# Multiplications of constants in TensorE's waits, in both routings and ahead of the second layer

### What does this kernel compute?

```python
xn = _layernorm(x)
x = x + L0_gnn(xn) + L0_mix(xn)            # attention over a mask, linear attention
xn = _layernorm(x)                         # first routing:
mixed = xn @ wqkv.T                        #   logits, 24 columns
# softmax(q k^T) v, top 2 of 8 experts per token, then per expert
#   silu(a) * g @ w2[e].T   with   a, g = split(x_rep @ w1[e].T)      (F = 352)
x = x + L0_ffn(xn)
xn = _layernorm(x)                         # second layer
x = x + L1_gnn(xn) + L1_mix(xn)
xn = _layernorm(x)                         # second routing:
aff = xn @ centroids.T                     #   logits, 8 columns; argmax over experts
# per expert: relu(h @ w1[e] + b1[e]) @ w2[e] + b2[e]                 (F = 512)
x = x + L1_ffn(xn)
```

### What does the change do?

A helper multiplies a 128x128 f16 identity with 384 f16 columns of a constant into a bank that holds nothing that is still needed, n times. It is called in thirteen places, two of them in the helper that lists rows, 151 matmuls in all; the one ahead of the second layer first waits for `x2_done`. The loop over the last two blocks of the second routing is written out.

```diff
--- before.py
+++ after.py
@@ -966,6 +966,10 @@
                                             xn[:, b, (4 * i + k) * P:(4 * i + k + 1) * P], ident)
                     last.then_inc(tp_ready, 1)
 
+            def keep_busy(n, to):
+                for _ in range(n):
+                    pe.matmul(bank[to][:, 0:N], id16, iota, start=True, stop=True)
+
             def logits(base, W, n, b):
 
                 pe.wait_ge(t_evicted, base + 2 * b + 2)
@@ -1156,8 +1160,11 @@
                     if b == 1:
                         pe.wait_ge(x1_done, NB)
                     logits(T_LN2, wqkv, 3 * NE, b - 1)
+            keep_busy(12, 4)
             turn_block(T_LN2, NB, NB - 1)
+            keep_busy(4, 6)
             logits(T_LN2, wqkv, 3 * NE, NB - 1)
+            keep_busy(34, 6)
 
             def rank_rows(R):
 
@@ -1170,9 +1177,12 @@
                     last = pe.matmul(bank[2][:, 120:128], ones16, A16[:, a, :], start=(a == 0), stop=(a == NB - 1))
                 last.then_inc(R.ranked, 1)
 
-            def list_rows(R, turns, of):
-
+            def list_rows(R, turns, of, spare):
+
+                keep_busy(3, spare)
                 for e in range(turns):
+                    if e:
+                        keep_busy(1, spare)
                     pe.wait_ge(R.slots, e + 1 if turns == NE else min(e, 1) + 1)
                     for b in range(NB):
                         last = pe.matmul(bank[3 if e == 0 else 4][:, e:e + 1], of(b, e), token[:, b:b + 1],
@@ -1230,7 +1240,8 @@
                     last.then_inc(S.dn_used, 1)
 
             rank_rows(R0)
-            list_rows(R0, NE, lambda b, e: slot[:, b, e, :])
+            list_rows(R0, NE, lambda b, e: slot[:, b, e, :], 6)
+            keep_busy(4, 6)
 
             def up_arrived0(e):
                 return lambda j: pe.wait_ge(quarter_in[j], 16 * e + 16)
@@ -1318,6 +1330,8 @@
             def arr(g):
                 return lambda r: 16 * (CH_L1 // 8 + g + 1)
 
+            pe.wait_ge(x2_done, 1)
+            keep_busy(11, 7)
             turn_block(T_LN3, 2 * NB, 0)
             for b in range(NB):
                 pe.wait_ge(t_evicted, T_LN3 + 2 * b + 2)
@@ -1399,14 +1413,18 @@
             pe.wait_ge(zf_done, 2)
             logits(T_FE, cent, NE, 0)
             fc_block(2, 1)
-            for b in range(1, NB):
-                turn_block(T_FE, 3 * NB, b)
-                logits(T_FE, cent, NE, b)
+            turn_block(T_FE, 3 * NB, 1)
+            logits(T_FE, cent, NE, 1)
+            keep_busy(30, 3)
+            turn_block(T_FE, 3 * NB, 2)
+            keep_busy(4, 7)
+            logits(T_FE, cent, NE, 2)
+            keep_busy(6, 7)
             rank_rows(R1)
             def pair_slots(b, i):
                 return hslot[:, b, 2 * i:2 * i + 2, :].rearrange("p e n -> p (e n)")
 
-            list_rows(R1, PAIRS, pair_slots)
+            list_rows(R1, PAIRS, pair_slots, 7)
             for n in range(DIRECT):
                 for b in range(NB):
                     last = pe.matmul(bank[5 + n][:, b * P:(b + 1) * P], pair_slots(b, PAIRS - DIRECT + n), id16,
@@ -1466,7 +1484,9 @@
                                                  skip_group_check=True)
                         last.then_inc(M1s.dn_used, 1)
 
+            keep_busy(18, 7)
             turn_pair_rows(0)
+            keep_busy(8, 7)
             for i in range(PAIRS):
                 up_pair(i)
                 if i:
```

### What does the profiler show before the change?

One profiled execution on the slowest core, in us unless ns is written; L12 is line 12 of the kernel. 1 busy time (PEld: TensorE's weight loads), 2 busy tenths in 40 slices (PEclk: granted clock), 3 DMA queues, 4 the chain that ended last, 5 costly groups with the idle time before them and its releaser, 6 DMA issues.

```text
span 1100.8 us, 9903 instructions
## 1 busy us (share of the span) xinstructions
PE 1006.9 (91%) x3368; PEld 542.8 (49%) x3368; DVE 356.8 (32%) x988; ACT 201.8 (18%) x415; POOL 321.5 (29%) x247
## 2 busy tenths in 40 slices
PE   3999999999999989999949999659999999976977
PEld 2555555555555435544535655324444565443322
DVE  3232572056000067602150011061120255674203
ACT  2114221111111128700021111111110111012310
POOL 3487887888788810000000000010000000001210
PEclk9999999999999999999969999969999999995998
DMA  9956535653544630021348888632432116455993
GB/s 213 251 103 134 148 100 134 145 104 81 146 100 97 186 128 2 1 96 57 128 162 264 324 327 320 251 138 72 166 103 95 39 58 242 161 190 211 411 338 129
DMA packets 64428, 174.84 MB, mean 159 GB/s; under 512 B 22801, under 2 KB 23409, under 8 KB 64257
## 3 DMA queue, kind: packets, MB, share of 16 engines
q1 hardware_dynamic: 39856, 148.13, 41.4%
q0 software_dynamic: 20960, 15.63, 8.2%
q10 hardware_dynamic: 3568, 10.54, 2.4%
HBM read 161.79 MB, written 12.47 MB: 158 GB/s over the span
## 4 chain that ended last, share of the span: by engine, by line
PE 47%; POOL 22%; DMA 14%; issue 8%; DVE 6%; ACT 1%; SPq 1%; DVEq 0%; POOLq 0%; ACTq 0%
PE bank L1008 11%; PE bank L984 10%; PE bank L1204 7%; POOL n_lo L536 7%; POOL n_hi L536 7%; POOL w_hi L536 4%; POOL w_lo L536 4%; PE bank L997 4%; DMA Y<-in_b 3%; PE bank L1229 3%; DMA n_hi<-G 3%; DMA n_hi<-count,ridx 2%; PE bank L1096 2%; PE bank L1344 1%; DMA Y<-xs,idx 1%
## 5 line engine op out<-in xcount | busy, mean ns | idle before, releaser
L997 PE MATMUL bank<-xnT,ring 128*128 128x384 f32 x896 | 292.0, 486 | 2.9 <-ACT xnT L693 1.3
L997 PEld LDWEIGHTS bank<-xnT,ring 128*128 128x128 f32 x896 | 170.0, 190 | 121.9 <-ACT Y L712 1.6
L589 POOL DMA_INDIRECT Y<-xs,idx x10 | 10.4, 1044 | 524.3 <-DVE idx L1775 439.5
L536 POOL DMA_INDIRECT n_hi<-count,ridx x48 | 83.2, 1734 | 19.2 <-issue 13.7
L536 POOL DMA_INDIRECT n_lo<-count,ridx x48 | 82.2, 1713 | 17.6 <-issue 14.0
L1008 PE MATMUL bank<-ring,Y 128*128 128x512 f32 x192 | 83.6, 594 | 0.0
L1008 PE MATMUL bank<-ring,xnT 128*128 128x512 f32 x192 | 82.7, 592 | 0.0
L997 PE MATMUL bank<-Y,ring 128*128 x256 | 82.7, 486 | 0.0
L1204 PE MATMUL bank<-ring,Y 128*128 128x352 f32 x256 | 79.3, 469 | 0.7 <-issue 0.7
L984 PE MATMUL bank<-ring,Y 128*128 128x512 f32 x160 | 70.0, 593 | 0.0
L712 ACT ACTIVATE Y<-bank,sbias,scale 128x384 f32 (+1 forms) x48 | 32.2, 671 | 205.6 <-PE bank L997 205.6
(11 more groups left out here) (290 smaller groups left out, 1085.3 us busy)
## 6 DMA issues: line engine op xcount, KB each, us to landing
ring<-in_stream SPq DMA_DIRECT2D x144, 512.0 KB, 3.9
ring<-in_up SPq DMA_DIRECT2D x32, 704.0 KB, 5.6
Y<-in_stream SPq DMA_DIRECT2D x18, 512.0 KB, 11.1
G<-in_stream SPq DMA_DIRECT2D x16, 512.0 KB, 9.4
ring<-in_dn SPq DMA_DIRECT2D x7, 1024.0 KB, 5.9
rows<-keys SPq DMA_DIRECT2D x10, 512.0 KB, 5.7
ys<-Y ACTq DMA_DIRECT2D x10, 512.0 KB, 7.2
xnT<-in_stream SPq DMA_DIRECT2D x6, 512.0 KB, 10.7
```

Source lines behind the costliest of these rows:

```text
L536: pool.indirect_dma_start(table, bass.IndirectOffsetOnAxis(ap=at[:, e:e + 1], axis=0), what[:, e:e + 1], None, **how).then_inc(done, 16)
L589: pool.indirect_dma_start(dst, None, src, bass.IndirectOffsetOnAxis(ap=idx[:, col:col + 1], axis=0))\
L997: last = pe.matmul(bank[to][:, 0:N], ring[:, r, k * P:(k + 1) * P], rhs(k), start=(k == 0), stop=(k == KB - 1))
```

### How long did it take before?

| what | before |
|---|---|
| time, median of 3 (lowest to highest) | 1101.73 us (1097.52 to 1103.39) |
| the profiled execution: time, span | 1102.75 us, 1100.8 us |
| TensorE busy (matmul), mean granted clock | 1006.9 us (91%), 0.958 |
| VectorE, ScalarE, GpSimd busy | 356.8, 201.8, 321.5 us |
| TensorE's wait ahead of the ranking, first routing | 6.48 us |
| wait ahead of the last transposes, ranking, gathered rows, second routing | 5.53, 1.57, 3.24 us |
| wait ahead of the second layer | 20.69 us |
| from x2 of the first block to its normalised rows | 723.65 to 727.4 us |
| first 16, next 16 matmuls of the second layer | 9.06, 7.03 us |
| logits of one block: middle block, last block, first routing | 1.86, 3.61 us |
| transposes of one block: second block, first block of the second layer | 1.04, 1.97 us |
| matmul of 6 x 128 columns in f16, second routing | 0.80 us |

### What did the forecast say?

TensorE was taken to leave its waits on VectorE chains and gathers at half clock, slowing the chain that sets the end; savings of 5.4, 2.5 and 3.1 us sum to 11.0 us, giving 1091.0 us, range 1086.0 to 1098.0.

### Did it help?

The edit saved 0.84% of the run time.

| | before | changed |
|---|---|---|
| time, median (lowest to highest), 4 runs each | 1102.56 us (1097.52 to 1105.29) | 1093.23 us (1088.65 to 1095.67) |
| ratio of the times, 95% interval | | 0.9916 (0.9892 to 0.9941) |
| the profiled execution: time, span | 1102.75, 1100.8 us | 1095.67, 1093.7 us |
| TensorE busy, mean granted clock | 1006.9 us, 0.958 | 1024.6 us, 0.978 |

The kernel became faster by 0.84%, some 9.3 us. TensorE is busy for 17.7 us more and yet the program ends sooner.

The account below looks back on a forecast made before the run.

Parts of the forecast that it names:

- That the gains add up along one chain: First routing 5.4 us, second layer 2.5 and second routing 3.1 were summed as 11.0 us off the path.
- One extra matmul 0.16 us, the 34 ahead of the first ranking 5.4 us: Estimated at full clock from f32 matmul spacing; the 34 would fit inside the 6.5 us wait ahead of ranking.
- First routing, 5.4 us forecast: Routing 0 path savings: logits 1.8 us, transposes and ranking about 1.1, first up product 2.45; 5.4 us together.
- the 1.1 us for transposes and ranking: In the first routing, transposes and ranking together would take about 1.1 us less.
- Second layer, 2.5 us forecast: At the second layer's start, first 16 matmuls fall from 9.06 to about 7.0 us; with the transposes 2.5 us.
- Second routing up to the ranking, forecast 3.1 us with the ranking itself: Routing 1, up to the gather: transposes 0.9 us, logits 1.9, ranking 0.3, together 3.1 us that stay.
- take no time from the path if the clock holds: The extra matmuls placed before waits cost the path nothing, provided the clock holds.
- the opposing way that the prediction named: In either routing, 34 fillers at 0.32 us take 10.9 us, overrunning by 4 us; about 1110 us; slower given 0.05.
- That what is gained behind the last gather is lost to the weights: Second routing: gathered rows' transposes and up product give 2.7 us more, counted as lost to waiting for weights.

### Why was the prediction right, and which of its steps missed?

The forecast was 1091.0 us in a range of 1086 to 1098, 11.0 us less than before; measured were 1093.23 us, 9.3 us less than the 1102.56 of before (ratio 0.9916, 0.9892 to 0.9941).

**The main cause.** Real matmuls on the chain that sets the end ran at 2.4 GHz instead of 1.2 GHz, because 384-column matmuls ran in the waits ahead of them. Shown: the last logits of the first routing fell from 3.61 to 1.97 us and its first up product from 11.91 to 9.71 us; with the same 151 extra matmuls cut to 8 columns the kernel took 1101.27 us against 1101.24 (ratio 0.9993), with the last logits at 3.61 us and the first up product at 12.55 us. The Trainium skill, page "TensorE: Matmul & The Clock Gate", section "Part 1: The HAM clock gate", says that "the default state is throttled, and activity releases the throttle". The traces agree in these two stretches: a granted clock of 0.50 over 16 idle us ahead of the second layer before the change, and 1.00 over the 19 us of unbroken work from 1011 us on in the changed kernel.

**That the gains add up along one chain: right.** Kept in one place alone, the extra matmuls of the first routing gave a ratio of 0.9946, those ahead of the second layer 0.9969, those of the second routing 0.9970. By these times the three come to 12.7 us, against 9.3 us for all together; the intervals are too wide to tell the two apart. Over eight profiles, four with and four without the wide matmuls in each place, the distances up to the second expert's up product, over the start of the second layer, and up to the second ranking shrank by 3.9 us (46.0 to 42.1), 2.9 us (13.0 to 10.1) and 2.05 us (24.0 to 22.0), 8.8 us together.

**One extra matmul 0.16 us, the 34 ahead of the first ranking 5.4 us: right.** The estimate halved the spacing of an f32 matmul of the same width; the f16 ones ran at 0.167 us each and the 34 took 5.69 us, inside their wait. At 2.4 GHz this is about one clock cycle per column, against two for f32 (16 matmuls of 384 columns in 5.16 us); the rows don't say that these two are passes.

**First routing, 5.4 us forecast, 4.2 measured in the two traces.** The first up product gave 2.2 us (11.91 to 9.71), the logits 1.64 (3.61 to 1.97, forecast 1.8). The term that was mis-sized is the 1.1 us for transposes and ranking. In the trace of before the last block's transposes still ran at full clock (1.09 us), so there was nothing to gain there, and the short ranking matmuls gave 0.02 us. (In three other profiles without wide matmuls there these transposes took 1.92, 1.62 and 1.51 us, so this part varies.) The gathered rows' transposes shrank from 1.97 to 1.30 us, but began 0.25 us later after the ranking than before, behind four matmuls that ran at half clock.

**Second layer, 2.5 us forecast, 2.76 measured.** The first 16 matmuls fell from 9.06 to 7.13 us, and the transposes with the wait behind them from 2.66 to 1.82. The eleven extra matmuls ahead of them never stood in the way: 3.34 us, and 3.70 us in the kernel that had only them, in a wait of 3.74.

**Second routing up to the ranking, forecast 3.1 us with the ranking itself, measured 1.63.** The sum took it that the extra matmuls "take no time from the path if the clock holds", and here the condition failed. In the changed kernel the clock fell at 980 us, while the 30 ahead of the last transposes ran; they took 6.71 instead of 5.0 us, and the transposes started 0.87 us late, which all but cancelled what they gained (1.97 to 1.04 us). The logits gave 1.63 us of the forecast 1.9, the ranking's own matmuls 0.01 us of 0.3. Of three profiles with 30 matmuls in this wait, the transposes were late in two; in the third the clock stayed at full, the 30 took 5.04 us, and the gain up to the ranking was 2.46 us, as it was with 22 in their place. This is the opposing way that the prediction named, extra matmuls at half clock that overrun their wait, but by 0.87 us here and 0.25 us behind the first routing's lists instead of by 4 us in either routing; the 34 kept the full clock.

**That what is gained behind the last gather is lost to the weights: right.** Behind the ranking the second pair's product gained 2.26 us in the two traces (it began 18.40 and now 16.14 us after it), where 2.7 were forecast, and the last group of matmuls only 0.30. The place where it is lost is the next load of weights: in six profiles whose chain passes it, it was released 19.3 to 20.1 us after the ranking with the 18 and 8 extra matmuls behind the second routing's lists (13 and 8 in one of them), and 22.0 to 23.0 us after it without. It landed 36.0 to 36.3 us after the ranking with them and 35.8 to 36.3 us without. With these 26 alone left out the first pair took 5.39 us again, and the distance from the ranking to the last group was 92.87 us, not longer than the 93.85 with them. Over the eight profiles this distance is 93.4 us with and 93.5 without, though single ones go from 92.1 to 94.7. The loads there run at a DMA share of 1.03 and 411 GB/s for 19 us. By times it isn't settled: the ratio was 0.9933 (0.9913 to 0.9953) without the 26 and 0.9916 (0.9892 to 0.9941) with them.

**The sum.** 4.2 + 2.76 + 1.63 + 0.30 (what is left behind the ranking) - 0.3 (the gather back into x, which took that much longer in this trace) is 8.6 us in the two traces; by times it is 9.3.

What stays open is what a better count would give. Fewer in three waits (22 instead of 30, 13 instead of 18, 2 instead of 4) took 1094.92 us, ratio 0.9921, no different from the changed kernel; in its profile the clock did not fall where the surplus had cost 0.87 us, so that cost wasn't tried under equal conditions.

### What carries over to other kernels?

Where a short burst of matmuls on the critical chain follows an idle stretch, compare it with the same burst in mid-stream: 3.61 against 1.86 us is the clock, and discarded wide matmuls in the wait can buy it back, if they fit the wait at the clock that they get. Size them for the wait at the slower of the two rates where the trace shows the clock falling, since a surplus stands ahead of ready work in the same queue; here 30 of them held the transposes up by some 0.87 us in two profiles of three. Put none where the next wait ends on saturated DMA: there the 26 took 1.8 us off the first pair's product, and the load of weights behind it landed no sooner.

### What did the runs show of the hardware that was not expected?

The clock fell while TensorE was busy without a gap. In the changed kernel the stretch from 980 to 984 us has 4.00 us busy and a granted clock of 0.57; before it lay logits of 8 columns and 0.74 us of idle time, and before these full block rows. The kernel with the wide matmuls of the second routing alone showed the same:

```profile
982.00:984.00 2.00, 2.00 (x12) 1.49 (x12) 1.83 (x6) 0.00 (x0) 0.00 (x0) 0.61 0.17 70
984.00:986.00 2.00, 2.00 (x9) 0.92 (x8) 1.93 (x4) 0.00 (x0) 0.00 (x0) 0.54 0.00 0
```

In the kernel without the 18 and 8 behind the second routing's lists, the same instructions at the same distances from each other as in the changed kernel (within 0.02 us) kept 1.00:

```profile
978.00:980.00 2.00, 2.00 (x15) 1.22 (x15) 1.86 (x5) 0.00 (x0) 0.00 (x0) 1.00 0.06 23
980.00:982.00 2.00, 2.00 (x14) 1.23 (x13) 1.61 (x4) 0.20 (x1) 0.00 (x0) 1.00 0.03 8
```

So the moment of a fall isn't set by these instructions and their distances alone; what else sets it stays open. The two profiles shown here are of different chips, so a difference between chips isn't excluded. The rise varies as well: the second layer's first 16 matmuls, with nothing ahead of them, took 9.06, 10.04 and 10.15 us in three profiles. The Trainium skill, page "TensorE: Matmul & The Clock Gate", section "Part 1: The HAM clock gate", calls the number of slow matmuls at a kernel's start "run-variable". The three durations here, at a restart in mid-kernel, vary too.

Being busy with narrow work did not raise the clock here either: in the kernel whose extra matmuls have 8 columns TensorE was busy for 3.52 of 4.00 us from 556 to 560 us, first with the logits of 24 columns and then with 34 matmuls of 8 columns, at a clock of 0.50. Those matmuls also cost little: the 34 took 1.06 us.
